# A two-layer kernel with fused attention: longest-unused PSUM bank, and a softmax one step further ahead in the first four tiles

## The chip, the cores and the metric

The kernel runs on one core of a Trainium2 chip (trn2). The metric is the device time of one launch in microseconds, and less is better. The time given for a kernel is the median of several runs.

## The reference

The input is x of 1024 tokens by 256 values, batch 1, and two layers follow each other. Each layer scales and shifts a layer norm by values made from a small condition vector, runs an attention-like block, adds it with a gate, and does the same with a feed-forward block.

```
layer 0: x += ga * mamba2(ln(x)*(1+ca)+sa)        # projection, conv, chunked scan, gate, projection
         x += gb * moe(ln(x)*(1+cb)+sb)           # 8 experts, top 1, capacity 128, and a shared expert
layer 1: qkv = h @ w_qkv.T; q, gate: 16 heads x 128; k, v: 4 heads x 128
         q, k = rope(layernorm(q)), rope(layernorm(k))
         attn = softmax(causal(q @ k.T / sqrt(128)))
         x += ga * ((attn @ v) * sigmoid(gate)) @ w_o.T
         hid = silu(h @ w_gate) * (h @ w_up)      # 1024 wide
         x += gb * (keep the 2 largest of each 4 of hid) @ w_down
```

## The kernel before, in words

Layer 0 runs from the start to about 226 us of the profiled span and is not touched. Layer 1 works on 8 tiles of 128 tokens with 16 heads each, 128 pairs of tile and head in all. A pair has a number n = 16 * tile + head. Scores of a pair in tile i have (i + 1) * 128 keys, so a row has 128 keys in tile 0, 512 in tile 3 and 1024 in tile 7. To keep precision, probabilities, q, k, v and the weights are each split into two float16 halves, a high one and a low one (the remainder), and a product is three matmuls.

The order of all engines is written out by hand. layer1_steps makes a list of steps: one opening entry (FIRST), then the steps n from -4 to 127, then the end (TAIL). Every engine walks the same list. In step n it does its part of the softmax chain for a pair some steps ahead, and the side work that BESIDE lists for n modulo 16: projections of the next tile (qp, v, gate), the output projection of the tile before (wo), and the feed-forward of earlier tiles (gu, sparse, hsT, down). LEAD adds work for the first steps. Semaphores alone tie the engines together; no engine does its list out of order.

The softmax chain of a pair n has these links:

- TensorE, `scores(n)`, in step n-4 ahead of the step's side work: q times k into the score slot S0 or S1 by n modulo 2, then a mask matmul (mask_h). It waits until the slot's last user has been read, which is the exponential of pair n-2, and, for a head that begins a group of four, for the turned q (and k) of that group.
- VectorE, `row_max(n)` (L1666), step n-4, behind the side work listed under A.
- ScalarE, `exponential(n)` (L1219) and `scale_sum(n)` (L1224), step n-3, ahead of the side work. It reads the score slot, frees it, and writes the row `pr[n % 2]`. It waits for the maximum and for the low half of pair n-2.
- VectorE, `invert_sum(n)` (L1671), step n-3, behind the A work and just ahead of that step's row_max, which is of pair n+1.
- ScalarE, `split_hi(n)` (L1230), step n-3, behind the side work. It waits for the reciprocal and until the DMA transpose of pair n-2, which reads the same row of `ph`, has landed. It writes the high half.
- VectorE, `split_lo(n)` (L1675), step n-2, at the step's start. It waits for the high half and writes the low half.
- SyncE, `turn_p(n)` (L637), step n-2: one DMA transpose of both halves into PT, which has three buffers. SyncE also issues the transposes of q and k (L648), two for each group, in its side work.
- TensorE, `values(n)`, step n, behind the side work: waits for that transpose and multiplies with v.

All matmuls of `mm` are at L682. A q or k group passes through TensorE (qp), ScalarE (square, L1280), VectorE (turn, L1723 and L1724; L1724 frees the bank), GpSimd (sum, L1965), VectorE (shift, L1734), ScalarE (half, L1288), GpSimd (rest, L1970) and the two DMA transposes (L648). The turned q of a tile's first group is issued by SyncE in step 9 of the tile before, behind that step's turn_p. down is read by VectorE at L1797.

The 8 banks of PSUM are shared out by `layer1_jobs` ahead of time. The score slots S0 and S1 take two banks each once rows are longer than 512 keys (bank 0 with X0's bank 1, bank 2 with X1's bank 3); O0 and X0 hold outputs; M0, M1 and M2, and X1 while WIDE holds, take side work. A job of side work gets the slot `slots[turns % len(slots)]`, where `turns` counts all jobs of side work. There are six slots for the first twelve jobs, then three, four from step -1 to step 55 (WIDE), then three again, and special sets in the last steps. A job waits until the last user of its slot has been read (`claim`). The sequence around the change of sets, as step: job, slot, is

```
53: qp(4,0) M2, h4T(2) X1    54: down(1) M0         56: qp(4,1) M0, gu(2,0) M1
57: gate(3,2) M2, gu(2,1) M0    58: gu(2,2) M1, v(4) M2    59: qp(4,2) M0
```

In step 57 TensorE does scores of pair 61, gate(3,2), gu(2,1), values of pair 57, in this order; in step 58 scores of pair 62, gu(2,2), v(4), values of pair 58. In step 11 it does scores of pair 15, qp(1,2) and values of pair 11, and in step 12 it begins with the scores of pair 16.

Of the kernel before, what the change touches and what calls it, by code (L numbers as in the profile page):

```python
# [179 lines left out]
S_AHEAD, EXP_AHEAD, LO_AHEAD, PV_AHEAD = 4, 3, 2, 0  # L180
# [3 lines left out]
def layer1_steps():  # L184
# [4 lines left out]
    for n in range(-S_AHEAD, NHEADS):  # L189
# [35 lines left out]


# [12 lines left out]
WIDE = range(-1, 3 * HQ + 8)  # L239
# [3 lines left out]
def layer1_jobs(steps):  # L243
    jobs = []
    turns = 0
    for n, works in steps:
        if n is not None and live(n + S_AHEAD):
            jobs.append((("S", *head(n + S_AHEAD)), f"S{(n + S_AHEAD) % 2}"))
        for at, work in enumerate(works.get("PE", ())):
# [5 lines left out]
            jobs.append((work[:2] if work[0] in ("wo", "down") else work, slots[turns % len(slots)]))  # L255
            turns += 1
# [6 lines left out]
def build(nc, consts_d, tables_d, vectors_d, x_d, W_in_d, W_out_d, Wg_d, W1_d, W3_d, W2_d, sw1_d,  # L263
# [4 lines left out]
    with ctx:  # L268
# [128 lines left out]
        pr = two(T)  # L397
        ph_words = r.take(2 * T)
        ph = ph_words.bitcast(F16).rearrange("p (b n) -> p b n", b=2)
        PT_words = r.take(3 * T)  # L400
# [156 lines left out]
        def _(sp):  # L557
# [72 lines left out]
            def turn_p(n):  # L630
# [6 lines left out]
                sp.dma_start_transpose(PT[:, b, 0:2 * (i + 1), :], ph[:, n % 2, 0:2 * keys(n)]).then_inc(p_turned[b], 16)  # L637
# [32 lines left out]
        def _(pe):  # L670
# [367 lines left out]
            for n, works in steps:  # L1038
                if n is not None and live(n + S_AHEAD):
                    scores(n + S_AHEAD)  # L1040
                for work in works.get("PE", ()):
                    beside_pe(work)
                if n is not None and live(n + PV_AHEAD):
                    values(n + PV_AHEAD)
# [4 lines left out]
        def _(eng):  # L1049
# [163 lines left out]
            def exponential(n):  # L1213
# [3 lines left out]
                if n >= 2:  # L1217
                    eng.wait_ge(p_lo, n - 1)
                ac(pr[:, n % 2, 0:keys(n)], bank(("S", i, h))[:, 0:keys(n)], ACT.Exp, bias=nmax[:, n % 4:n % 4 + 1],  # L1219
# [6 lines left out]
            def split_hi(n):  # L1226
                eng.wait_ge(rinv_ready, n + 1)
                if n >= 2:
                    p_landed(eng, n - 2)
                ac(ph[:, n % 2, 0:keys(n)], pr[:, n % 2, 0:keys(n)], ACT.Copy,  # L1230
# [90 lines left out]
            for n, works in steps:  # L1321
                if n is not None and live(n + EXP_AHEAD):
                    exponential(n + EXP_AHEAD)
                    scale_sum(n + EXP_AHEAD)
                for work in works.get("ACT", ()):
                    beside_act(work)
                if n is not None and live(n + EXP_AHEAD):
                    split_hi(n + EXP_AHEAD)
# [3 lines left out]
        def _(eng):  # L1332
# [340 lines left out]
            def split_lo(n):  # L1673
                eng.wait_ge(p_hi, n + 1)
                stt(ph[:, n % 2, keys(n):2 * keys(n)], pr[:, n % 2, 0:keys(n)], rinv[:, n % 4:n % 4 + 1],  # L1675
                    ph[:, n % 2, 0:keys(n)], ALU.mult, ALU.subtract).then_inc(p_lo, 1)
# [124 lines left out]
            for n, works in steps:  # L1801
# [6 lines left out]
                if n is not None and live(n + EXP_AHEAD):  # L1808
                    invert_sum(n + EXP_AHEAD)
                if n is not None and live(n + S_AHEAD):  # L1810
# [226 lines left out]
```

## Time and profile before

| what | value |
|---|---|
| median of 3 runs | 750.96 us (749.64 to 755.05) |
| the profiled execution, its own time | 754.39 us |
| its span, first to last instruction | 752.6 us |
| TensorE busy | 662.1 us, 88% |
| VectorE busy | 566.4 us, 75% |
| ScalarE busy | 448.4 us, 60% |
| GpSimd busy | 308.6 us, 41% |
| mean granted TensorE clock | 0.959 |

The profile is one execution. Names: PE is TensorE's matmuls and PEld its weight loads, DVE is VectorE, ACT is ScalarE, POOL is GpSimd, SPq is the DMA queue that SyncE fills. A busy share says how full an engine is, not whether it sets the time; that is read from what each engine waited for. The granted clock is the share of the full 2.4 GHz that TensorE was given; 0.5 is its lower level, 1.2 GHz.

### The profile page before, as it was taken

How to read it: one execution, taken by the hardware profiler on the slowest of the kernel's cores; microseconds unless marked ns; L12 is line 12 of the kernel's file. 1: busy time of each engine (PE TensorE's matmuls, PEld its weight loads, DVE VectorE, ACT ScalarE, POOL GpSimd, SP SyncE). 2: the span in 40 equal slices, each digit the busy share in tenths (PEclk: the TensorE clock that was granted, in tenths of full speed). 3: DMA queues.
4: the chain of work that ended last, by engine and by line, in shares of the span. 5: the costliest groups of instructions: out<-in, count | busy, mean ns of one | idle time of the engine just before them, and what ended most of it. 6: DMA issues, size and time to landing. Idle time of an engine off the chain costs nothing.

```text
span 752.6 us, 14824 instructions
## 1 busy us (share of the span) xinstructions
PE 662.1 (88%) x5082; PEld 472.5 (63%) x5082; DVE 566.4 (75%) x1221; ACT 448.4 (60%) x1214; POOL 308.6 (41%) x395
## 2 busy tenths in 40 slices
PE   5999998998777768889989799989999999999977
PEld 4546666688334546557656567757766776687654
DVE  4687776737456885789889778878987997997635
ACT  2765552333236666775774866766877687767611
POOL 2005775600486445447437426435542642320000
PEclk9989999699998989999999989999999999999999
DMA  9202800744215444444446544646575565656610
GB/s 322 80 1 83 308 1 17 257 140 143 74 42 107 127 128 102 101 75 79 94 95 84 105 78 99 120 92 126 100 141 119 99 145 120 147 130 140 133 25 15
DMA packets 220459, 82.67 MB, mean 110 GB/s; under 512 B 197377, under 2 KB 214629, under 8 KB 220384
## 3 DMA queue, kind: packets, MB, share of 16 engines
q1 hardware_dynamic: 218464, 78.62, 45.6%
q0 software_dynamic: 768, 2.06, 0.9%
q10 hardware_dynamic: 1152, 1.05, 0.4%
q8 instruction: 41, 0.67, 0.4%
q14 instruction: 34, 0.28, 0.1%
HBM read 29.30 MB, written 4.19 MB: 45 GB/s over the span
## 4 chain that ended last, share of the span: by engine, by line
PE 43%; DVE 17%; issue 11%; DMA 10%; ACT 9%; POOL 7%; SPq 3%; ACTq 0%; DVEq 0%; POOLq 0%
PE psum L682 41%; DMA arena<-arena 6%; DVE arena L1666 2%; ACT arena L1219 2%; DVE arena L1724 2%; DVE arena L1675 1%; SPq L648 1%; DMA arena<-dtb 1%; POOL arena L1965 1%; ACT arena L1230 1%; DVE arena L1734 1%; DVE arena L1683 1%; DMA x<-in_x 1%; SPq L637 1%; ACT arena L1280 1%
## 5 line engine op out<-in xcount | busy, mean ns | idle before, releaser
L682 PE MATMUL psum<-arena 128*128 128x128 f16 (+6 forms) x4598 | 613.4, 292 | 67.4 <-ACT arena L1219 20.6
L682 PEld LDWEIGHTS psum<-arena 128*128 128x128 f16 (+2 forms) x4598 | 417.8, 122 | 233.1 <-issue 72.9
L1230 ACT ACTIVATE arena<-arena 128x128 f16<-128x128 f32 (+7 forms) x128 | 99.5, 777 | 112.9 <-DVE arena L1671 85.8
L1675 DVE SCALAR_TENSOR_TENSOR arena<-arena 128x128 f16<-128x128 f32 (+7 forms) x128 | 115.2, 900 | 39.6 <-ACT arena L1230 38.3
L1666 DVE TENSOR_REDUCE arena<-psum 128x1 f32<-128x128 f32 (+7 forms) x128 | 94.9, 742 | 17.5 <-PE psum L682 17.3
L1219 ACT ACTIVATE arena<-psum,arena 128x128 f32<-128x128 f32 (+7 forms) x128 | 94.2, 736 | 12.5 <-DVE arena L1666 12.3
L1837 POOL TENSOR_SCALAR ln_t<-ln_mv 128x1 f32<-128x1 f32 (+1 forms) x28 | 7.7, 274 | 95.6 <-DVE ln_mv L1357 94.4
L1280 ACT ACTIVATE arena<-psum 128x128 f32<-128x128 f32 x160 | 41.6, 275 | 5.1 <-PE psum L682 5.1
L1970 POOL TENSOR_TENSOR dtb<-arena,route 128x512 f16<-128x512 f32 x21 | 24.8, 1179 | 48.1 <-ACT route L1288 48.1
L1965 POOL TENSOR_TENSOR arena<-arena 128x512 f32<-128x512 f32 x24 | 38.4, 1600 | 10.2 <-DVE arena L1724 9.7
L1839 POOL TENSOR_TENSOR arena<-arena,half_neg 128x4 f32<-128x4 f32 x40 | 41.1, 1029 | 3.3
L1970 POOL TENSOR_TENSOR dtb<-g_row,route 128x512 f16<-128x512 f32 x16 | 18.8, 1178 | 48.4 <-ACT route L1288 48.4
L1734 DVE SCALAR_TENSOR_TENSOR arena<-arena 128x128 f32<-128x128 f32 x96 | 29.8, 371 | 8.2 <-issue 5.7
L1280 ACT ACTIVATION_READ_ACCUMULATOR arena<-psum 128x1 f32 x160 | 33.1, 207 | 0.0
L1837 POOL TENSOR_SCALAR arena<-arena 128x4 f32<-128x4 f32 x40 | 8.3, 207 | 60.0 <-ACT arena L1280 59.9
L1183 ACT ACTIVATE arena<-arena 128x512 f16<-128x512 f32 x20 | 11.7, 623 | 32.2 <-DVE arena L1612 22.6
L682 PE MATMUL psum<-mask_h,ident_h 128*128 128x128 bf16 x128 | 28.7, 224 | 0.0
L1224 ACT ACTIVATE arena<-arena 128x1 f32<-128x1 f32 x128 | 26.0, 203 | 4.0
L1916 POOL DMA_INDIRECT arena<-expert_outputs,slot_u x8 | 8.3, 1042 | 48.2 <-DVE arena L1632 46.5
L1401 DVE SCALAR_TENSOR_TENSOR arena<-arena,vectors 128x512 f32<-128x512 f32 x30 | 22.5, 768 | 6.4 <-ACT arena L1082 5.7
L1724 DVE TENSOR_TENSOR arena<-psum,arena 128x512 f32<-128x512 f32 x40 | 27.2, 681 | 0.0
L1965 POOL TENSOR_TENSOR g_row<-g_row,arena 128x512 f32<-128x512 f32 x16 | 23.3, 1455 | 7.2 <-DVE arena L1724 7.0
(195 smaller groups left out, 816.6 us busy)
## 6 DMA issues: line engine op xcount, KB each, us to landing
arena<-in_W SPq DMA_DIRECT2D x16, 352.0 KB, 7.9
arena<-in_wqkv SPq DMA_DIRECT2D x20, 256.0 KB, 2.9
arena<-arena SPq DMA_TRANSPOSE x134, 3.2
arena<-in_W SPq DMA_DIRECT2D x8, 256.0 KB, 4.9
arena<-in_wo SPq DMA_DIRECT2D x8, 256.0 KB, 3.1
arena<-in_wmod SPq DMA_DIRECT2D x3, 512.0 KB, 5.9
arena<-in_W_in SPq DMA_DIRECT2D x1, 1156.0 KB, 9.7
x<-in_x SPq DMA_DIRECT2D x2, 512.0 KB, 5.6
```

What stands on the lines that cost most here:

```text
L682: return nc.tensor.matmul(out, lhsT=lhsT, rhs=rhs, start=start, stop=stop)
L1219: ac(pr[:, n % 2, 0:keys(n)], bank(("S", i, h))[:, 0:keys(n)], ACT.Exp, bias=nmax[:, n % 4:n % 4 + 1], accum_out=rsum[:, n % 4:n % 4 + 1]) ...
L1224: ac(rsum_sc[:, n % 4:n % 4 + 1], rsum[:, n % 4:n % 4 + 1], ACT.Copy, scale=1.0 / P_SCALE).then_inc(rsum_scaled, 1)
L1230: ac(ph[:, n % 2, 0:keys(n)], pr[:, n % 2, 0:keys(n)], ACT.Copy, scale=rinv[:, n % 4:n % 4 + 1]).then_inc(p_hi, 1)
L1280: last = ac(rope_of(r_no, 1)[:, a, :], ps[:, a * P:(a + 1) * P], ACT.Square, accum_out=q_ss[:, r_no % 2, a:a + 1])
L1666: nc.vector.reduce_max(nmax[:, n % 4:n % 4 + 1], bank(("S", i, h))[:, 0:keys(n)], AX_X, negate=True).then_inc(maxed, 1)
L1675: stt(ph[:, n % 2, keys(n):2 * keys(n)], pr[:, n % 2, 0:keys(n)], rinv[:, n % 4:n % 4 + 1], ph[:, n % 2, 0:keys(n)], ALU.mult, ALU.subtrac ...
L1724: tt(t2.rearrange("p h (r d) -> p h r d", r=2), by_head(ps).rearrange("p h (r d) -> p h r d", r=2)[:, :, ::-1, :], table(rope_S[:, qk, :]) ...
L1734: last = stt(t[:, a, :], t[:, a, :], q_rs[:, b, a:a + 1], rope_E[:, qk, :], ALU.mult, ALU.add)
L1839: return tt(out, tmp, half_neg[:, 0:n], ALU.pow)
L1965: tt(t1, t1, t2, ALU.add).then_inc(rope_sum, 1)
L1970: tt(lo, rope_of(r_no, 0), hi, ALU.subtract).then_inc(qk_lo, 1)
```

## The change

Three things change in layer 1.

First, a job of side work takes, of the slots allowed to it, the one whose last use lies longest ago in the order of jobs (slots never used come first), and WIDE reaches three steps further, to step 58.

Second, the scores of pair n+5 and the exponential and sum of pair n+4 are made in step n while these pairs are below 64 (tiles 0 to 3), one step earlier than before; from pair 64 on they are made at the old distance, so that step 59 has no scores and step 60 no exponential. `due` says which pair is due. The steps begin at -5. The row maximum moves with the scores and the reciprocal with the exponential. The high half stays at step n-3 of its pair, but for pairs below 64 it stands ahead of ScalarE's side work and behind the exponential of the next pair.

Third, for pairs below 64, whose rows have at most 512 keys, the same memory of `pr` and `ph` is cut into four rows in place of two. The exponential then waits for the low half of pair n-4 and the high half for the landed transpose of pair n-4. Pairs 64 and 65, the first with long rows, wait for the two short rows that lie under each.

```diff
@@ -177,7 +177,9 @@
     "POOL": [("rstd", "ln4", LAST), ("h4T", LAST)],
     "SP": [("store", BEFORE_LAST), ("store", LAST)],
 }
-S_AHEAD, EXP_AHEAD, LO_AHEAD, PV_AHEAD = 4, 3, 2, 0
+SHORT = 4 * HQ
+S_AHEAD, EXP_AHEAD = (5, 4), (4, 3)
+HI_AHEAD, LO_AHEAD, PV_AHEAD = 3, 2, 0
 TILE_AT = {"stats": 2, "norm": 2, "rstd": 2}
 
 
@@ -186,7 +188,7 @@
 
 
     steps = [(None, FIRST)]
-    for n in range(-S_AHEAD, NHEADS):
+    for n in range(-S_AHEAD[0], NHEADS):
         t, h = divmod(n, HQ)
         works = {}
         for eng, placed in (BESIDE[h] if n >= 0 else {}).items():
@@ -223,6 +225,14 @@
     return n is not None and 0 <= n < NHEADS
 
 
+def due(n, ahead):
+
+    if n is not None and 0 <= n + ahead[0] < SHORT:
+        return n + ahead[0]
+    if n is not None and SHORT <= n + ahead[1] < NHEADS:
+        return n + ahead[1]
+
+
 
 
 
@@ -236,24 +246,26 @@
 CENTRED = (8, 0, 1, 2, 3)
 MAIN_SLOTS = ("M0", "M1", "M2")
 WIDE_SLOTS = ("M0", "M1", "M2", "X1")
-WIDE = range(-1, 3 * HQ + 8)
+WIDE = range(-1, 3 * HQ + 11)
 ALL_SLOTS = ("M0", "M1", "M2", "O0", "S0", "S1")
 
 
 def layer1_jobs(steps):
     jobs = []
-    turns = 0
+    used_at = {}
     for n, works in steps:
-        if n is not None and live(n + S_AHEAD):
-            jobs.append((("S", *head(n + S_AHEAD)), f"S{(n + S_AHEAD) % 2}"))
+        scored = due(n, S_AHEAD)
+        if scored is not None:
+            jobs.append((("S", *head(scored)), f"S{scored % 2}"))
         for at, work in enumerate(works.get("PE", ())):
             slots = ALL_SLOTS if n is None and at < 12 else WIDE_SLOTS if n in WIDE else MAIN_SLOTS
             if work[0] in ("wo", "down") and len(work) > 2 and work[2]:
                 continue
             if n is not None and n >= NHEADS + min(LAST_WO) - HQ:
                 slots = ("M2",) if work[0] == "wo" else ("M0", "M1") if n < NHEADS else ("M0", "M1", "S0", "S1")
-            jobs.append((work[:2] if work[0] in ("wo", "down") else work, slots[turns % len(slots)]))
-            turns += 1
+            slot = min(slots, key=lambda s: used_at.get(s, -1))
+            used_at[slot] = len(jobs)
+            jobs.append((work[:2] if work[0] in ("wo", "down") else work, slot))
         if n is not None and live(n + PV_AHEAD) and (n + PV_AHEAD) % 4 == 0:
             group = (n + PV_AHEAD) // 4
             jobs.append((("O", *divmod(group, 4)), "X0" if group < 14 and group % 2 else "O0"))
@@ -394,9 +406,12 @@
         v = v_words.bitcast(F16).rearrange("p (i v n) -> p i v n", i=NT, v=2)
         ffn_staged = [v_words[:, 2 * 512:3 * 512], v_words[:, 3 * 512:4 * 512]]
         qT = r.take(HQ * P).bitcast(F16).rearrange("p (v h t) -> p v h t", v=2, h=HQ)
-        pr = two(T)
+        pr_words = r.take(2 * T)
+        pr = pr_words.rearrange("p (b n) -> p b n", b=2)
+        pr_of = lambda n: pr_words.rearrange("p (b n) -> p b n", b=4)[:, n % 4] if n < SHORT else pr[:, n % 2]
         ph_words = r.take(2 * T)
         ph = ph_words.bitcast(F16).rearrange("p (b n) -> p b n", b=2)
+        ph_of = lambda n: ph_words.bitcast(F16).rearrange("p (b n) -> p b n", b=4)[:, n % 4] if n < SHORT else ph[:, n % 2]
         PT_words = r.take(3 * T)
         PT = PT_words.bitcast(F16).rearrange("p (b j t) -> p b j t", b=3, j=2 * NT)
         cmp_last = PT_words[:, 0:T].bitcast(BF16).rearrange("p (v c g) -> p v c g", v=2, c=8)
@@ -634,7 +649,7 @@
                 elif n == 1:
                     turned(sp, 2)
                 sp.wait_ge(p_lo, n + 1)
-                sp.dma_start_transpose(PT[:, b, 0:2 * (i + 1), :], ph[:, n % 2, 0:2 * keys(n)]).then_inc(p_turned[b], 16)
+                sp.dma_start_transpose(PT[:, b, 0:2 * (i + 1), :], ph_of(n)[:, 0:2 * keys(n)]).then_inc(p_turned[b], 16)
 
             def turn_qk(work):
                 _, i, c = work
@@ -1036,8 +1051,9 @@
                     last.then_inc(is_filled(work), 1)
 
             for n, works in steps:
-                if n is not None and live(n + S_AHEAD):
-                    scores(n + S_AHEAD)
+                scored = due(n, S_AHEAD)
+                if scored is not None:
+                    scores(scored)
                 for work in works.get("PE", ()):
                     beside_pe(work)
                 if n is not None and live(n + PV_AHEAD):
@@ -1214,9 +1230,11 @@
                 i, h = head(n)
                 eng.wait_ge(maxed, n + 1)
                 landed(eng, ("S", i, h))
-                if n >= 2:
+                if n >= SHORT:
                     eng.wait_ge(p_lo, n - 1)
-                ac(pr[:, n % 2, 0:keys(n)], bank(("S", i, h))[:, 0:keys(n)], ACT.Exp, bias=nmax[:, n % 4:n % 4 + 1],
+                elif n >= 4:
+                    eng.wait_ge(p_lo, n - 3)
+                ac(pr_of(n)[:, 0:keys(n)], bank(("S", i, h))[:, 0:keys(n)], ACT.Exp, bias=nmax[:, n % 4:n % 4 + 1],
                    accum_out=rsum[:, n % 4:n % 4 + 1]).then_inc(is_drained(("S", i, h)), 1)
 
             def scale_sum(n):
@@ -1225,9 +1243,14 @@
 
             def split_hi(n):
                 eng.wait_ge(rinv_ready, n + 1)
-                if n >= 2:
+                if SHORT <= n < SHORT + 2:
+                    p_landed(eng, 2 * n - SHORT - 4)
+                    p_landed(eng, 2 * n - SHORT - 3)
+                elif n >= SHORT:
                     p_landed(eng, n - 2)
-                ac(ph[:, n % 2, 0:keys(n)], pr[:, n % 2, 0:keys(n)], ACT.Copy,
+                elif n >= 4:
+                    p_landed(eng, n - 4)
+                ac(ph_of(n)[:, 0:keys(n)], pr_of(n)[:, 0:keys(n)], ACT.Copy,
                    scale=rinv[:, n % 4:n % 4 + 1]).then_inc(p_hi, 1)
 
             def beside_act(work):
@@ -1319,13 +1342,17 @@
                     ac(hsT_of(i)[:, 4 * g:4 * g + 4, :], ps.rearrange("p (h t) -> p h t", h=4), ACT.Copy).then_inc(is_drained(work), 1)
 
             for n, works in steps:
-                if n is not None and live(n + EXP_AHEAD):
-                    exponential(n + EXP_AHEAD)
-                    scale_sum(n + EXP_AHEAD)
+                powered = due(n, EXP_AHEAD)
+                if powered is not None:
+                    exponential(powered)
+                    scale_sum(powered)
+                halved = n + HI_AHEAD if n is not None else None
+                if live(halved) and halved < SHORT:
+                    split_hi(halved)
                 for work in works.get("ACT", ()):
                     beside_act(work)
-                if n is not None and live(n + EXP_AHEAD):
-                    split_hi(n + EXP_AHEAD)
+                if live(halved) and halved >= SHORT:
+                    split_hi(halved)
 
 
         @block.vector
@@ -1672,8 +1699,8 @@
 
             def split_lo(n):
                 eng.wait_ge(p_hi, n + 1)
-                stt(ph[:, n % 2, keys(n):2 * keys(n)], pr[:, n % 2, 0:keys(n)], rinv[:, n % 4:n % 4 + 1],
-                    ph[:, n % 2, 0:keys(n)], ALU.mult, ALU.subtract).then_inc(p_lo, 1)
+                stt(ph_of(n)[:, keys(n):2 * keys(n)], pr_of(n)[:, 0:keys(n)], rinv[:, n % 4:n % 4 + 1],
+                    ph_of(n)[:, 0:keys(n)], ALU.mult, ALU.subtract).then_inc(p_lo, 1)
 
             def gated(i, g):
                 job = ("O", i, g)
@@ -1805,10 +1832,11 @@
                     gated((n - 1) // HQ, (n - 1) % HQ // 4)
                 for work in works.get("A", ()):
                     beside_dve(work)
-                if n is not None and live(n + EXP_AHEAD):
-                    invert_sum(n + EXP_AHEAD)
-                if n is not None and live(n + S_AHEAD):
-                    row_max(n + S_AHEAD)
+                powered, scored = due(n, EXP_AHEAD), due(n, S_AHEAD)
+                if powered is not None:
+                    invert_sum(powered)
+                if scored is not None:
+                    row_max(scored)
                 for work in works.get("B", ()):
                     beside_dve(work)
 
```

## Rows read from the trace of the kernel before

**Rows 1.** Page, busy time of each engine.
```profile
PE 662.1 (88%) x5082; PEld 472.5 (63%) x5082; DVE 566.4 (75%) x1221; ACT 448.4 (60%) x1214; POOL 308.6 (41%) x395
```

**Rows 2.** Windows: length, busy of PE PEld DVE ACT POOL, clock, DMA share, GB/s.
```profile
226.00:276.00 50.00, 33.38 (x252) 22.70 (x250) 37.73 (x99) 33.36 (x123) 27.26 (x36) 0.87 0.50 120
276.00:326.00 50.00, 41.62 (x330) 30.12 (x329) 38.09 (x98) 34.25 (x127) 25.56 (x36) 0.89 0.45 101
326.00:426.00 100.00, 89.22 (x776) 64.37 (x774) 85.06 (x193) 69.12 (x228) 53.62 (x66) 1.00 0.50 87
426.00:446.00 20.00, 16.73 (x127) 9.85 (x124) 13.97 (x31) 12.67 (x40) 6.41 (x9) 0.83 0.48 86
446.00:700.00 254.00, 243.60 (x2363) 180.66 (x2361) 219.97 (x395) 184.58 (x455) 101.96 (x115) 1.00 0.60 122
```

**Rows 3.** Waits (total, times, longest) in 226:276, then 276:326, then 326:426.
```profile
PE psum L682 <- ACT arena L1219: 7.1, 8, 2.3
PE psum L682 <- DMA arena<-arena: 5.5, 5, 2.5
...
DVE arena L1675 <- ACT arena L1230: 2.8, 3, 1.3
...
PE psum L682 <- ACT arena L1219: 5.1, 4, 2.4
PE psum L682 <- DMA arena<-arena: 2.3, 3, 1.3
...
PE psum L682 <- ACT arena L1219: 6.6, 5, 3.0
PE psum L682 <- DMA arena<-arena: 2.5, 2, 1.7
```

**Rows 4.** Waits of ScalarE and VectorE in 226:446.
```profile
ACT arena L1230 <- DVE arena L1671: 33.0, 22, 4.1
ACT arena L1230 <- DMA arena<-arena: 17.4, 11, 4.4
...
ACT arena L1219 <- DVE arena L1666: 3.6, 4, 1.6
...
DVE arena L1675 <- ACT arena L1230: 20.1, 22, 3.2
```

**Rows 5.** Timeline around step 57: start, duration, engine, line, operation, [idle before].
```profile
422.07 0.42 DVE L1797 SCALAR_TENSOR_TENSOR xtmp<-psum,g_row 128x256 f32<-128x256 f32 x1
...
426.76 1.50 PE L682 MATMUL psum<-arena 128*128 128x128 f16 x24
...
430.71 0.68 DVE L1724 TENSOR_TENSOR arena<-psum,arena 128x512 f32<-128x512 f32 x1
...
431.53 5.28 PE L682 MATMUL psum<-arena 128*128 128x512 f16 x21 [3.27 <-DVE arena L1724]
```

**Rows 6.** Windows before and behind that wait, columns as in rows 2.
```profile
428.00:430.00 2.00, 0.27 (x5) 0.09 (x2) 1.82 (x6) 1.75 (x11) 1.13 (x3) 1.00 0.50 133
...
430.00:438.00 8.00, 6.47 (x27) 3.23 (x28) 4.18 (x10) 3.12 (x7) 2.91 (x4) 0.57 0.46 99
```

**Rows 7.** Timeline around the longest wait for an exponential, steps 45 to 48.
```profile
384.55 0.72 ACT L1230 ACTIVATE arena<-arena 128x512 f16<-128x512 f32 x1 [1.16 <-DVE arena L1671]
...
389.39 0.73 ACT L1230 ACTIVATE arena<-arena 128x512 f16<-128x512 f32 x1
...
390.85 0.82 PE L682 MATMUL psum<-arena 128*128 128x512 f16 x3 [3.02 <-ACT arena L1219]
```

**Rows 8.** Timeline around the scores of pairs 15 and 16.
```profile
268.58 0.34 PE L682 MATMUL psum<-arena 128*128 128x128 f16 x3 [0.36 <-ACT arena L1219]
...
269.57 1.19 SPq L648 DMA_TRANSPOSE arena<-route  x1
...
270.81 1.26 SPq L648 DMA_TRANSPOSE arena<-dtb  x1
...
273.40 0.60 PE L682 MATMUL psum<-arena 128*128 128x256 f16 x3 [2.95 <-DMA arena<-dtb]
```

## The prediction

> **What bounds the kernel now.** I read the page first, then a table by stage, then the waits of each engine inside the stages that the diff touches, and last the time line around the longest of those waits. TensorE is busy 662.1 of 752.6 us [rows 1], so only its idle time and its slow clock can be won. The table by stage [rows 2] shows where these are. From 446 to 700 us (tiles 4 to 7) TensorE is busy 243.60 of 254 us at full clock: hardly anything to win, and the diff changes only bank names there. From 226 to 446 us (tiles 0 to 3) it is busy 33.38 of 50, 41.62 of 50, 89.22 of 100 and 16.73 of 20 us: 39.1 us idle, with granted clocks of 0.87, 0.89, 1.00 and 0.83. The reader should see in [rows 3] what these waits are: TensorE waited 7.1 + 5.1 + 6.6 = 18.8 us for the exponential at L1219 (it frees the score bank) and 5.5 + 2.3 + 2.5 = 10.3 us for transposed probabilities or q/k. Behind them ScalarE and VectorE wait for each other [rows 4]: ScalarE's high half (L1230) 33.0 us for the reciprocal (L1671) and 17.4 us for an earlier transpose that still reads its buffer, VectorE's low half (L1675) 20.1 us for the high half.
>
> **Part 1, the banks.** While the same slots stay in use, "longest ago" and the old counter give the same distance between two users of a bank; I wrote both orders out by hand from the step table. They differ where the set of slots changes. At step 56 the old counter falls from four slots to three in a bad phase: ("gu",2,1) of step 57 gets M0, used two jobs before by ("qp",4,1) of step 56. That is the row of 3.27 us in [rows 5]: TensorE's previous matmuls end at 428.26 and the next start at 431.53, when the rotation L1724 (430.71 + 0.68) has drained the bank. With the change ("gu",2,1) gets X1, last used by ("down",1), which VectorE had read by 422.49 [rows 5]. The next claim of the bank of ("qp",4,1) is then ("gu",2,2), one step later. Between lie the 21 matmuls that took 5.28 us at half clock, so an estimated 2.64 at full: TensorE comes to it at 430.9, the bank is free at 431.4, and 0.5 us of waiting at most is left. So 3.27 - 0.5 = 2.8 us go for certain if nothing else is late. The wait was also followed by a slow stretch: the granted clock from 430 to 438 us was 0.57 [rows 6], and TensorE was busy almost throughout after the wait. The lost part is 8 x 0.43 = 3.4 us. Term A lies between 2.8 and 6.2; I take 5.0, nearer the upper end, because from 428 to 430 us, right before, the clock was still 1.00 [rows 6]. The stage around it has room: ScalarE and VectorE, 12.67 and 13.97 us busy of 20 [rows 2], wait for TensorE after it.
>
> The rule that bears on this is in the Trainium skill, "TensorE: Matmul & The Clock Gate", section "What's actually happening": the array's clock is low by default and activity raises it, so an avoided pause also gives back the slow stretch behind it. By the rule term A would be 6.2; by the wait alone 2.8. The full clock before the pause and 0.57 behind it agree with the rule.
>
> The three more wide steps cost nothing: X1's last job, at step 57, is drained two steps before the score of head (4,1) at step 61 needs that bank. At the start X1 is now the first choice in place of the last, and in the last tile gate(7,3) waits for gu(6,2) instead of wo(7) right behind it; both sit in stretches without a wait for a bank. I price each at 0, with 0.3 either way.
>
> **Part 2, softmax one step ahead in tiles 0 to 3.** No matmul, activation or vector instruction is added or removed; each is as long as before. What moves: the scores of head n+5 instead of n+4, exponential and sum n+4 instead of n+3; the high half stays at n+3, but stands before ScalarE's other work of the step instead of behind it, and its reciprocal was made a step before. Four rows in place of two replace "transpose n-2 has landed" by "n-4". So two waits vanish: L1230 for L1671 and L1230 for DMA. The DMA one is real: four rows take it away. The other only moves. The exponential of step n must still wait for the row maximum that VectorE makes in step n-1 behind its other work, and before the change the high half waited at the same place of VectorE's order for the reciprocal, which ends just ahead of that maximum. What is gained is that the high half's own time (0.73 us at 512 keys) no longer stands between ScalarE's side work and the exponential that frees the bank.
>
> Worked on the longest case [rows 7]: TensorE waited 3.02 us until 390.85 for an exponential. Ahead of it stood the side work of step 46 and the high half of 389.39 (0.73 us); ScalarE had lost 1.16 us for the reciprocal just before (384.55). 0.73 + 1.16 = 1.9 us of 3.02 go, 63 percent; the side work itself stays. In tiles 1 to 3 the waits for exponentials are 5.1 + 6.6 = 11.7 us and for transposes 2.3 + 2.5 = 4.8 [rows 3]. Low halves come earlier by what VectorE waited for them, so I let half of the transposes' waits go: 2.4. Of the first I take 55 percent: 6.4. Together 8.8. Not all of it stays won: VectorE is busy 85.06 of 100 us in tiles 2 and 3 [rows 2], and will more often be the one that is late. Term B: 6.0. Its ends are 0 (the waits only change their name) and 16.5 (all of them go). In these stages the clock loss is 50 x 0.11 = 5.5 us between 276 and 326 us; if a third of the pauses goes, about a quarter of that comes back. Term C: 1.5, with ends 0 and 5.5.
>
> Tile 0 is another matter. Its end is the wait of 2.95 us at 273.40 for the turned q of tile 1 [rows 8], whose transposes were issued at 269.57 and 270.81, behind VectorE's step 9. Scores of head 16 now stand in step 11, not 12. VectorE gets to step 9 earlier by what it waited for high halves, 2.8 us [rows 3]; but TensorE, once released, has step 11's other work still before it, which took from 268.8 to about 270.5 (up to 273.40 - 2.95), 1.7 us, and the half step after. Term D: 2.8 - 2.3 = 0.5, with ends -3 and 4 (the part of 7.1 + 5.5 us of waits that the q chain doesn't hold). The other first heads of a group have more room in the step table: the turned q or k that they need is issued three or more steps ahead. That of each tile's head 0 is now issued two steps ahead, and only before head 16 does TensorE already wait for it.
>
> The last costs: at step 59 no score and at step 60 no exponential is made, which returns the lead of one step. The total work is the same, so I cost it at 0. The queue of SyncE issues the same transposes in the same order; only the data come sooner. Nothing is added to GpSimd.
>
> **The sum.** A 5.0 + B 6.0 + C 1.5 + D 0.5 = 13.0 us. The profiled execution took 754.39 us (span 752.6 and 1.8 around it), so it would take 741.4. The median of the runs shown is 750.96, 3.4 lower; taking the same sum from it gives 738.0 us, which is my forecast.
>
> **Rivals.** (1) Only the banks pay. For it: the wait for the reciprocal has a twin in the wait for the maximum at the same place of VectorE's order, and VectorE is at 85 percent. Against: buffers waited on for 17.4 us are truly freed. Gain 3 to 7: 746. (2) The new plan moves no wait off the path: another bank or turn is late behind ("gu",2,1) and ScalarE's lead is used up by its side work. Gain 0 to 2: 750. Against it: the emptied X1 is free 6 us before it is asked for. (3) The early scores block TensorE: it takes its matmuls in order, so scores of head 16 that wait for the turned q hold up step 11's projection and values. The q was there at 273.40; TensorE stood at step 11's scores at 268.58 [rows 8]. The pause grows from 2.95 to 4.8 us, the slow stretch behind it costs what it did at 430 us, 3.4, step 11's 2.3 us are then done late, and for head 20, next in that order, I allow 1: 8.6 us lost. It decides if the q chain isn't quicker and A and B return under half: 750.96 + 8.6 - 3 = 757, slower. (4) More goes than I think: B and C both near their upper ends, gain 20 to 25: 728.
>
> The Trainium skill, same page, section "What overlaps and what doesn't", says of matmuls that they start and end strictly in program order. That is the rule against this change and gives rival 3; the trace agrees, since no matmul started between 270.5 and 273.40 although step 12's side work stood behind the blocked scores.
>
> **How the numbers follow.** The main case (gain 8 to 20 us) gets 0.61, rival 1 0.20, rival 2 0.07, rival 3 0.05, rival 4 0.07. About 1 percent, 7.5 us, is what a measurement of this kernel can tell from no change. Faster by more: main case and rival 4, 0.68. Within: rivals 1 and 2, 0.27. Slower: 0.05. The range from 728.5 to 750.5 leaves out rival 3, part of rival 2 and the far end of rival 4.
>
> **What would show it.** Right: no wait of 3 us for L1724 near 430 us and a clock near 1 behind it; waits of L1230 for DMA gone in tiles 0 to 3; VectorE's waits of L1675 for L1230 mostly gone there; TensorE's 18.8 us for L1219 down to about 10; L1219 waiting more for L1666 than its 3.6 us. Tile 4 should start 11 to 15 us sooner and the stretch behind it be as long as before. Wrong: TensorE waits for L1219 near 18 us again (rival 1), or a pause of 5 us ahead of head 16 (rival 3), or the lead gained by tile 4 lost again behind it.

## The result, and the profile after

| | kernel before | with the change |
|---|---|---|
| median of 5 runs | 753.31 us (749.64 to 755.05) | 746.56 us (743.69 to 747.05) |
| profiled execution, span | 754.39 us, 752.6 us | 743.69 us, 741.9 us |

The ratio is 0.990, with a 95% interval of 0.9865 to 0.9935. The change is faster by 6.75 us, not by the 13.0 of the forecast. The two profiled executions lie further apart, 10.7 us: that of the change was the fastest of its five. With five runs the kernel before also stands at 753.31, not at 750.96 as in the three that the prediction had. In two later comparisons the change took 746.22 against 753.45 us and 745.63 against 754.14.

The windows of the kernel with the change, columns as in [rows 2]; the stages end earlier, since the kernel is ahead:

```profile
226.00:276.00 50.00, 33.37 (x261) 22.99 (x259) 40.09 (x107) 35.31 (x136) 26.89 (x37) 0.86 0.48 122
276.00:326.00 50.00, 41.45 (x330) 29.02 (x328) 36.31 (x94) 33.47 (x126) 26.06 (x35) 0.90 0.43 93
326.00:415.00 89.00, 82.97 (x737) 61.45 (x736) 81.49 (x184) 65.72 (x214) 53.41 (x65) 1.00 0.52 95
415.00:436.00 21.00, 20.52 (x199) 13.30 (x197) 18.93 (x42) 13.86 (x44) 9.80 (x11) 1.00 0.52 108
436.00:689.00 253.00, 241.45 (x2315) 178.57 (x2313) 216.91 (x390) 182.27 (x451) 100.15 (x114) 0.99 0.60 121
```

Against [rows 2], the stretch around step 57 went from 3.3 us idle at clock 0.83 to 0.5 us idle at 1.00. The first two stages kept their clock loss: 50 x 0.13 + 50 x 0.11 = 12.0 us before, 50 x 0.14 + 50 x 0.10 = 12.0 after. The late stage fell from a clock of 1.00 to 0.99.

Its waits between 226 and 446 us, which answer to [rows 3] and [rows 4] (L1237 is the exponential, L1693 the maximum, L1253 the high half, L1698 the reciprocal, L1702 the low half, L1751 the rotation's last read):

```profile
ACT arena L1237 <- DVE arena L1693: 47.0, 40, 4.5
...
PE psum L697 <- ACT arena L1237: 15.7, 11, 2.5
...
PE psum L697 <- DMA arena<-arena: 7.8, 8, 1.4
PE psum L697 <- DMA arena<-dtb: 6.6, 3, 5.0
...
DVE arena L1702 <- ACT arena L1253: 2.6, 1, 2.6
...
ACT arena L1253 <- DVE arena L1698: 2.2, 2, 1.4
...
PE psum L697 <- DVE arena L1751: 1.4, 3, 1.0
```

Three things stand out. ScalarE's 17.4 us of waits for landed transposes are gone. Its 33.0 us for the reciprocal fell to 2.2, but 47.0 us for the maximum stand in their place, where 3.6 stood before. And TensorE, whose idle time and slow clock alone count, still waits 15.7 us for exponentials (18.8 before), 7.8 for probabilities (10.3) and 6.6 for turned q and k (3.0). In tiles 1 to 3, where the prediction priced these waits, they are, from 276 to 326 and from 326 to 415 us:

```profile
PE psum L697 <- ACT arena L1237: 5.1, 3, 2.5
PE psum L697 <- DMA arena<-arena: 1.4, 2, 0.8
...
PE psum L697 <- ACT arena L1237: 3.5, 2, 1.9
PE psum L697 <- DMA arena<-arena: 1.5, 2, 1.0
```

So 11.7 us for exponentials became 8.6, and 4.8 for probabilities became 2.9.

How far the kernel has come is best read from the mask matmul that ends each pair's scores. It must be taken at the same place of TensorE's order. Step 56 begins with the scores of pair 60 in the kernel before and with those of pair 61 in the change, which is one step further ahead; the scores of pair 64 stand in step 60 and those of pair 80 in step 76 in both. For pairs 0, 60, 64 and 80 in the kernel before, and 0, 61, 64 and 80 in the change:

```profile
227.80 0.22 PE L682 MATMUL psum<-mask_h,ident_h 128*128 128x128 bf16 x1
...
422.75 0.22 PE L682 MATMUL psum<-mask_h,ident_h 128*128 128x128 bf16 x1
...
443.84 0.22 PE L682 MATMUL psum<-mask_h,ident_h 128*128 128x128 bf16 x1
...
506.72 0.22 PE L682 MATMUL psum<-mask_h,ident_h 128*128 128x128 bf16 x1
```

```profile
226.05 0.22 PE L697 MATMUL psum<-mask_h,ident_h 128*128 128x128 bf16 x1
...
415.90 0.22 PE L697 MATMUL psum<-mask_h,ident_h 128*128 128x128 bf16 x1
...
430.30 0.22 PE L697 MATMUL psum<-mask_h,ident_h 128*128 128x128 bf16 x1
...
495.90 0.22 PE L697 MATMUL psum<-mask_h,ident_h 128*128 128x128 bf16 x1
```

From such starts comes the table below, for the kernels of this study that the argument needs; each line is one profile. Pair 0 itself began between 225.9 and 232.2 us in the profiles, though nothing ahead of it was changed, so the stretches behind it are the cleaner measure.

| kernel (us) | pair 0 to step 56 | step 56 to 60 | pair 0 to step 60 | step 60 to 76 | step 76 to the end |
|---|---|---|---|---|---|
| before | 195.0 | 21.1 | 216.0 | 62.9 | 245.9 |
| the change | 189.9 | 14.4 | 204.3 | 65.6 | 246.0 |
| e5 the change again | 189.0 | 14.6 | 203.6 | 66.0 | 247.2 |
| e15 the change again | 189.0 | 14.4 | 203.4 | 66.2 | 247.2 |
| e1 banks alone | 194.0 | 15.5 | 209.6 | 63.0 | 246.1 |
| e2 softmax part alone | 189.5 | 17.3 | 206.7 | 62.7 | 246.2 |
| e3 longest use ago, WIDE as before | 194.0 | 19.9 | 213.8 | 62.9 | 247.7 |
| e4 four rows alone | 190.7 | 16.6 | 207.3 | 64.4 | 246.0 |
| e6 four rows and banks | 189.0 | 14.8 | 203.8 | 64.7 | 246.3 |
| e12 the change, jobs swapped | 191.8 | 14.1 | 205.8 | 62.1 | 243.4 |
| e14 rows, banks, jobs swapped | 189.5 | 14.8 | 204.2 | 60.9 | 243.4 |

Up to step 60 the change won 11.8 us in its profile (216.04 against 204.25); from there to step 76 it gave 2.7 back, 3.1 and 3.3 in its other two profiles.

### The profile page after: what moved, and what is told of

It is laid out like the page before. It is cut to its first block, busy times and chain, and to the rows that moved or that the text cites. A ratio compares the mean times of both kernels' runs of the same rounds, so it can differ in the third digit from the quotient of the medians.

```text
span 741.9 us, 14821 instructions
## 1 busy us (share of the span) xinstructions
PE 658.9 (89%) x5082; PEld 471.1 (64%) x5082; DVE 565.8 (76%) x1221; ACT 447.4 (60%) x1214; POOL 310.9 (42%) x395
## 4 chain that ended last, share of the span: by engine, by line
PE 26%; DVE 16%; ACT 9%; issue 8%; DMA 4%; POOL 4%; SPq 1%; DVEq 0%; ACTq 0%; POOLq 0%
PE psum L697 25%; DMA arena<-arena 3%; DVE arena L1693 3%; ACT arena L1237 3%; DVE arena L1702 2%; DVE arena L1751 2%; DMA arena<-dtb 2%; ACT arena L1303 1%; DVE arena L1710 1%; ACT arena L1253 1%; POOL g_row L1993 1%; DVE arena L1817 1%; DVE arena L1761 1%; DVE g_row L1761 1%; DVE arena L1785 1%
## 5 line engine op out<-in xcount | busy, mean ns | idle before, releaser
L1253 ACT ACTIVATE arena<-arena 128x128 f16<-128x128 f32 (+7 forms) x128 | 98.4, 769 | 64.2 <-DVE arena L1698 52.9
L1237 ACT ACTIVATE arena<-psum,arena 128x128 f32<-128x128 f32 (+7 forms) x128 | 94.9, 741 | 57.1 <-DVE arena L1693 56.8
L1702 DVE SCALAR_TENSOR_TENSOR arena<-arena 128x128 f16<-128x128 f32 (+7 forms) x128 | 113.3, 885 | 19.6 <-ACT arena L1253 18.4
L1693 DVE TENSOR_REDUCE arena<-psum 128x1 f32<-128x128 f32 (+7 forms) x128 | 95.1, 743 | 17.7 <-PE psum L697 17.6
L1865 POOL TENSOR_SCALAR arena<-arena 128x4 f32<-128x4 f32 x40 | 8.2, 205 | 62.7 <-ACT arena L1303 62.5
L1199 ACT ACTIVATE arena<-arena 128x512 f16<-128x512 f32 x20 | 11.7, 623 | 32.2 <-DVE arena L1639 22.6
L1751 DVE TENSOR_TENSOR arena<-psum,arena 128x512 f32<-128x512 f32 x40 | 27.3, 682 | 0.0
L1710 DVE SCALAR_TENSOR_TENSOR arena<-arena,psum 128x512 f32<-128x512 f32 x32 | 21.8, 682 | 6.6 <-PE psum L697 6.6
```

The lines of the kernel that those rows point to most:

```text
L1237: ac(pr_of(n)[:, 0:keys(n)], bank(("S", i, h))[:, 0:keys(n)], ACT.Exp, bias=nmax[:, n % 4:n % 4 + 1], accum_out=rsum[:, n % 4:n % 4 + 1]). ...
L1253: ac(ph_of(n)[:, 0:keys(n)], pr_of(n)[:, 0:keys(n)], ACT.Copy, scale=rinv[:, n % 4:n % 4 + 1]).then_inc(p_hi, 1)
L1693: nc.vector.reduce_max(nmax[:, n % 4:n % 4 + 1], bank(("S", i, h))[:, 0:keys(n)], AX_X, negate=True).then_inc(maxed, 1)
L1702: stt(ph_of(n)[:, keys(n):2 * keys(n)], pr_of(n)[:, 0:keys(n)], rinv[:, n % 4:n % 4 + 1], ph_of(n)[:, 0:keys(n)], ALU.mult, ALU.subtract). ...
L1710: stt(cols, cols, 1.0, by_head(bank(job)), ALU.add, ALU.mult).then_inc(is_drained(job), 1)
L1751: tt(t2.rearrange("p h (r d) -> p h r d", r=2), by_head(ps).rearrange("p h (r d) -> p h r d", r=2)[:, :, ::-1, :], table(rope_S[:, qk, :]) ...
```

## The experiments

**e1, e2: the two parts alone.** e1 is the kernel before with the new choice of slot and the longer WIDE; e2 is the change without these.

```diff
-WIDE = range(-1, 3 * HQ + 8)
+WIDE = range(-1, 3 * HQ + 11)
...
-jobs.append((..., slots[turns % len(slots)]))
-turns += 1
+slot = min(slots, key=lambda s: used_at.get(s, -1))
+used_at[slot] = len(jobs)
+jobs.append((..., slot))
```

> Banks alone: the slot of longest use ago and WIDE to step 58, softmax as before. Theory 1 (most of the measured gain is the bank wait and the slow stretch behind it): 5 to 7 us faster than before, ratio 0.991 to 0.993, and the wait of about 3.3 us for L1724 near 430 us is gone with the clock near 1 behind it. Theory 2 (the banks give little, because another wait takes the place, and the softmax gives the rest): at most 3 us faster. The prediction's term A was 5.0 with ends 2.8 and 6.2.

> Softmax part alone: lead of one step and four rows in tiles 0 to 3, banks by the old counter and WIDE to step 55. Theory 1: at most 3 us faster, since ScalarE's wait for the reciprocal turns into one for the maximum and the pause ahead of pair 16 grows from 2.95 to about 5 us; the wait for L1751 (the rotation) near 425 us is there as before. Theory 2: 4 to 8 us faster (the prediction's B, C and D were 8.0 together).

Measured, against 753.77 us before: e1 749.93 us, ratio 0.996 (0.9933 to 0.9987); e2 746.09 us, ratio 0.9908 (0.9871 to 0.9945). e1's gain of 3.8 us lies between the two theories. In its profile the wait of 3.27 us is gone (0.59 us is left, for L1725 at 429.39 us) and the clock from 424 to 432 us is 1.00. But my first theory after the result, that the banks were most of the gain, fell: the softmax part alone is as fast as the whole change. Its timeline shows a part of why. The same wait that cost 3.27 us in [rows 5] is there, and so are the 21 matmuls behind it:

```profile
424.49 2.77 PE L696 MATMUL psum<-arena 128*128 128x512 f16 x21 [3.05 <-DVE arena L1750]
```

```profile
420.00:428.00 8.00, 4.95 (x52) 3.28 (x50) 5.67 (x14) 4.78 (x18) 4.54 (x6) 1.00 0.63 108
...
422.00:424.00 2.00, 0.00 (x0) 0.00 (x0) 2.00 (x5) 1.52 (x9) 1.78 (x3) 1.00 0.72 176
```

(The second fence has the window around it and one inside the wait, columns as in [rows 2].) The matmuls took 2.77 us, not 5.28: the clock stayed at 1.00. The wait is still there, the slow stretch behind it isn't. So in its profile either part is without the slow stretch, and together they can save it only once (whether e2 loses it for good or by chance, one profile can't tell; the last section comes back to it). By the medians the two parts would add up to 11.5 us; the change brought 6.75 to 8.5 in its three comparisons.

**e3: the choice of slot without the longer WIDE.** The WIDE line of the diff above is left out.

> Longest use ago alone, WIDE to step 55 as before. By the order of jobs gu(2,1) of step 57 still gets the bank of qp(4,1), two jobs before it. Theory 1 (it is the X1 of the three more steps that takes the wait away): no change, within 1 us, with the wait of about 3 us still there. Rival (the order of choice does it): 5 us faster.

Measured 754.14 us, ratio 1.0008 (0.9987 to 1.0028), with the wait in place:

```profile
430.86 4.44 PE L683 MATMUL psum<-arena 128*128 128x512 f16 x21 [3.26 <-DVE arena L1725]
```

With e1, where it is gone, this shows that it is the slot X1 in step 57 that takes the wait away. The longer WIDE with the old counter wasn't run.

**e4, e11: the rows alone.** The order of before, with four short rows; in e11 only `ph` has four.

```diff
-                if n >= 2:
+                if SHORT <= n < SHORT + 2:
+                    p_landed(eng, 2 * n - SHORT - 4)
+                    p_landed(eng, 2 * n - SHORT - 3)
+                elif n >= SHORT:
                     p_landed(eng, n - 2)
+                elif n >= 4:
+                    p_landed(eng, n - 4)
```

> Four short rows alone, with the order of before (scores 4, exponentials 3 ahead, high half behind the side work) and the old banks. Theory 1 (freed buffers take away ScalarE's 17.4 us of waits for DMA, but these mostly end on VectorE's place of the reciprocal anyway): 0 to 2 us faster, waits of L1230's line for DMA gone in tiles 0 to 3. Theory 2 (the rows are what pays in the softmax part): as fast as the softmax part alone.

> Four short rows for the high and low halves (ph) alone, two rows for the exponentials (pr), old banks and old order. Theory 3 (what pays is that the high half no longer waits for the transpose of pair n-2): as fast as four rows of both, 743 to 746. Rival (the exponential's earlier release counts too): 2 us or more slower than that.

Measured: e4 744.41 us against 753.77, ratio 0.9891 (0.984 to 0.9942); e11 748.08 against 754.79, ratio 0.9905 (0.9872 to 0.9939). The high half's waits for landed transposes are gone in both. Theory 1 had 0 to 2 us; the rows alone bring what the whole change brings. In the profiles they bring 4.3 of the 5.1 us that the change won up to step 56. In e4's, TensorE's wait in step 57 is still there but only 1.68 us long, and the 21 matmuls behind it take 2.77 us. Whether `pr` needs four rows as well the two intervals can't tell.

**e8: the step of lead alone.** The change with two rows, the waits of before and the banks of before.

> The step of lead alone, with the two rows of before and the old banks. Theory 3 (rows pay, lead does not): within 2 us of the kernel before, waits of ScalarE for a landed transpose back at 10 us or more. Rival (lead and rows are two ways to the same gain): 5 to 8 us faster.

Measured 789.93 us, ratio 1.0484 (1.0446 to 1.0523): 36 us slower, which neither theory had. Its waits between 224 and 446 us (L1234 is the exponential, L1694 the low half):

```profile
PE psum L696 <- ACT arena L1234: 51.8, 27, 5.2
```

```profile
ACT arena L1234 <- DVE arena L1694: 82.4, 49, 3.9
```

With two rows the exponential of pair n+4 waits in step n for the low half of pair n+2, which VectorE makes in the same step, and everything behind it on ScalarE waits too. The waits of the high half for a landed transpose did not come back to 10 us; they are 3.6. With two rows the lead is a loss.

**e5, e6: the change again, and rows and banks without the lead.**

> The change itself, unaltered, timed beside the next three. It took 746.56 us where the kernel before took 753.31. Theory 3 (rows and banks mend the same stretch, and the step of lead adds nothing): 744 to 748. Rival (the parts add up: 3 to 4 us of the banks and 8 to 9 of rows and lead): 741 to 742.

> Four short rows and the new bank rule with WIDE to step 58, order of before (no step of lead). Theory 3: as fast as the change or up to 3 us faster, 742 to 746, since the lead brings only the longer pause ahead of pair 16. Rival (the lead pays its share): 2 to 5 us slower than the change.

Measured against 753.45 us: e5 746.22, ratio 0.9891 (0.9854 to 0.9928); e6 744.89, ratio 0.988 (0.9844 to 0.9917). The rival, that the lead pays 2 to 5 us, is not seen. The profiles agree: rows and banks without the lead are at step 56 after 189.0 us, the change after 189.0 to 189.9.

**e7: scores of pair 16 late.** They move from the start of step 11 to its end.

```diff
                 for work in works.get("PE", ()):
                     beside_pe(work)
                 if n is not None and live(n + PV_AHEAD):
                     values(n + PV_AHEAD)
+                if scored == HQ:
+                    scores(scored)
```

> The change, but the scores of pair 16 stand at the end of step 11, behind its side work and values, in place of at its start. If the pause of 5.0 us ahead of them costs what rival 3 of the prediction said (1.7 us of side work and values done late), it is 1.5 to 3 us faster than the change, and TensorE's wait there falls to about 3 us. If the turned q of tile 1 sets the time of that stretch anyway, no change within 1 us.

The pause in the change and, in the second fence, in e7:

```profile
270.26 0.80 PE L697 MATMUL psum<-arena 128*128 128x256 f16 x3 [5.03 <-DMA arena<-dtb]
```

```profile
270.13 0.49 PE L699 MATMUL psum<-arena 128*128 128x256 f16 x3 [2.57 <-DMA arena<-dtb]
```

The pause halves, but pair 16 starts at the same moment: the turned q sets it. From pair 0 to the start of step 12 e7 took 44.9 us and the change 48.4, but to the start of step 16 they took 58.8 and 58.7: the work done late in the change is made up within four steps. The median was 742.77 us, ratio 0.9855 (0.9812 to 0.9898), 3.4 us below e5; the profile shows no place where these could be saved, and the intervals overlap.

**e9: maximum ahead of VectorE's A work, for short pairs.**

```diff
+                if scored is not None and scored < SHORT:
+                    row_max(scored)
                 for work in works.get("A", ()):
                     beside_dve(work)
...
-                if scored is not None:
+                if scored is not None and scored >= SHORT:
                     row_max(scored)
```

> The change with VectorE's row maximum of the short pairs ahead of the step's A work in place of behind it. In the change ScalarE's exponential waited 47.0 us for that maximum between 224 and 446 us, where before its high half had waited 33.0 us for the reciprocal. Theory 4 (the lead brings nothing because its wait ends at the same place of VectorE's order): that wait falls below 20 us, TensorE's wait for exponentials falls from about 15 to under 9 us, and the kernel is 3 to 8 us faster than the change. Rival (VectorE is itself full there, or the side work of ScalarE is what TensorE waits for): within 2 us of the change.

Measured 743.6 us against 754.79, ratio 0.9859 (0.9817 to 0.9901). Waits of the exponential for the maximum and of TensorE for the exponential, between 224 and 446 us:

```profile
ACT arena L1237 <- DVE arena L1693: 33.5, 34, 2.2
```

```profile
PE psum L697 <- ACT arena L1237: 11.3, 9, 2.0
```

The waits fall, though not as far as expected (33.5 in place of under 20, 11.3 in place of under 9), and 2.6 us between the medians of e5 and e9 are within their intervals.

**e10: e7 and e9 together.**

> Both of the last two: scores of pair 16 at the end of step 11, and the maximum ahead of the A work for short pairs but 16. Theory 4: as e9_max_early or up to 2 us faster, 737 to 742. The late scores of pair 16 by themselves moved the profiled pair 16 by only 0.3 us, so most of the 3.4 us between those two medians is expected to be scatter of the runs.

Measured 742.66 us, ratio 0.9847 (0.9809 to 0.9885), just above the 737 to 742 that were expected.

**e12 to e15: where 2.7 us were given back.** In tile 4 there are three slots, and gu(3,1) of step 73 takes the bank of qp(5,1) of step 72. The same wait in the kernel before, and in the change with its window behind it:

```profile
496.31 3.11 PE L682 MATMUL psum<-arena 128*128 128x512 f16 x27 [2.56 <-DVE arena L1724]
```

```profile
483.83 4.77 PE L697 MATMUL psum<-arena 128*128 128x512 f16 x27 [2.48 <-DVE arena L1751]
```

```profile
484.00:486.00 2.00, 2.00 (x6) 0.74 (x5) 0.48 (x1) 0.15 (x1) 1.60 (x2) 0.51 0.60 121
486.00:488.00 2.00, 2.00 (x18) 1.66 (x17) 1.08 (x3) 0.47 (x1) 0.00 (x0) 0.63 0.05 11
```

The wait is as long as before, but the same 27 matmuls take 4.77 us in place of 3.11: 1.7 us of slow clock that the kernel before didn't have here. Another 0.6 us was lost at the start of tile 4, at 442 us, where TensorE waited 1.64 us for an exponential and 0.99 in the kernel before. e12 takes the wait away by one swap; e13 has it on top of e10, e14 on top of e6; e15 is the change again.

```diff
-    8: {"PE": [("qp", 1, 1), ("gu", -1, 0)],
+    8: {"PE": [("gu", -1, 0), ("qp", 1, 1)],
```

> The change, with the job gu(-1,0) ahead of qp(1,1) in TensorE's step 8, so that with three slots gu(-1,1) takes the bank of a gu job and not the one that the rotation still has to read. Theory 5 (what the change won up to pair 64 is partly given back in tile 4, at the same kind of bank wait, 2.5 us at 484 us and a slow stretch of some 1.7 us behind it): the wait of 2.5 us for L1751 is gone, the stretch from the scores of pair 64 to those of pair 80 falls from 65.6 to 61 to 63 us, and the kernel is 3 to 6 us faster than the change. Rival (another wait takes its place, the rotation being late anyway): within 1 us of the change.

> Four rows, banks and swap, without the step of lead. If the lead is worth what the profiled segments say (pairs 0 to 56: 176.7 us without it, 174.8 with it), this is about 2 us slower than e12_swap; if it is worth nothing, equal within 1 us.

> Late scores of pair 16, maximum ahead of the A work for short pairs, and the swap in step 8, all on the change. If the parts add up: 736 to 740. Otherwise as e12_swap.

> The change itself once more, beside these three: 744 to 747, and the spread of its runs as the measure for the differences. In its profile the wait for L1751 of about 2.5 us in tile 4 is there again; the slow stretch behind it may be or not, as in the profiles so far.

| kernel | median | ratio to the 754.14 us before |
|---|---|---|
| e15 the change | 745.63 us (744.46 to 747.71) | 0.9896 (0.9856 to 0.9935) |
| e12 with the swap | 741.53 us (739.31 to 742.13) | 0.983 (0.9785 to 0.9875) |
| e14 the same without the lead | 738.47 us (734.67 to 740.8) | 0.9797 (0.9749 to 0.9844) |
| e13 lead, late 16, early maximum, swap | 736.94 us (734.51 to 741.99) | 0.9784 (0.9734 to 0.9834) |

The same matmuls in e12:

```profile
486.33 3.11 PE L697 MATMUL psum<-arena 128*128 128x512 f16 x27 [0.63 <-DVE arena L1785]
```

The wait for the rotation is gone and the clock is full; steps 60 to 76 take 62.1 us, as expected. The swap stands in step 8 of every tile, so it acts on the later tiles too: from step 76 to the end e12 and e14 take 243.4 us, where the kernels of the table without the swap take 245.9 to 247.7. Against the first profile of the change e12 won 3.5 us from step 60 to 76 and 2.6 behind it. In e15's profile, as in the other two of the change, the wait in tile 4 is there again (2.94 us) and the slow stretch as well (a clock of 0.54 from 488 to 490 us).

e14 is 3.1 us faster than e12, which neither of its expectations had. The 2 us that the lead was said to be worth there came from comparing the scores of pair 56 in both kernels; these stand in step 51 with the lead and in step 52 without it. Taken at the start of step 56 the lead had won nothing. In this comparison it rather costs, though the six runs of e12 and of e14 overlap at their ends, and e13, which has the lead with the late scores of pair 16 and the early maximum, is as fast as e14. e13 and e14 beat both kernels, and the change by 7 to 9 us.

## Why the prediction was wrong

**What came as said:** the direction; the wait for L1724 near 430 us is gone and the clock behind it is 1.00; the waits of L1230 for DMA are gone; the wait for the reciprocal turned into one for the maximum; tile 4 starts 13.5 us sooner (443.84 against 430.30 us, of which 1.75 stand ahead of pair 0 already). The pause ahead of pair 16 grew to 5.03 us, where rival 3 had 4.8. TensorE's waits for exponentials fell from 18.8 not to about 10 but to 15.7 (14.1 of them ahead of tile 4), and the stretch behind tile 3 wasn't as long as before.

**The steps that failed** are term B, which was too large, and the 0 at which everything from step 59 on was priced ("which returns the lead of one step", "hardly anything to win"). The sum by stretches, against the profile of the change:

| stretch | in the sum | measured |
|---|---|---|
| pair 0 to step 56 | B 6.0 + C 1.5 + D 0.5 = 8.0 | 5.1 |
| step 56 to 60 | A 5.0 | 6.7 |
| step 60 to 76 | 0 | -2.7 |
| step 76 to the end | 0 | -0.1 |
| together | 13.0 | 9.0 |

- **B** let 55 percent of TensorE's 11.7 us of waits for exponentials in tiles 1 to 3 go, 6.4 us. 3.1 went. Of the waits for transposes 1.9 went, where B had 2.4, but 1.6 us of new waits for turned q and k came. B took 0.73 + 1.16 us out of the chain ahead of one exponential, by moving the high half. e4, e6 and e14 show that this order brings nothing measurable, or costs, once four rows have taken the waits for transposes away: the exponential now waits for the maximum instead. What pays are the rows. The prediction had seen those 17.4 us and let them count for little.
- **From step 60 on** 2.7 us were lost where the sum had 0: 1.7 by a slow clock behind a wait that had stood there before without one, and 0.6 by a longer wait for an exponential, where the step of lead is returned. In all three profiles of the change 1.7 us of clock are lost there; in those of the kernel before, e1, e2 and e3 none. It isn't the lead, since e4 and e6 lose them without it; what it is stays open. With the wait gone in e12 the slow stretch is gone too.
- **C** expected 1.5 us of clock back between 276 and 326 us. It was 0.5 (50 x 0.11 before, 50 x 0.10 after), and with the stretch ahead of it 0 (12.0 us lost before and after).
- **D** was 0.5. The scores of pair 16 came 1.2 us earlier, relative to pair 0, but they now stand in step 11; at the start of step 16 TensorE was 0.8 us ahead (58.7 against 59.5). Rival 3 is refuted in its price: e7 halves the pause and is no further at step 16.
- **A** was not too large for its stretch, but its parts weren't the banks' alone. The slow stretch of 3.4 us was counted over 8 us of which TensorE stood idle for 1.5; by the 21 matmuls it cost 2.5 us (5.28 against 2.77). And e2's profile is without it too. Step 56 to 60 became 5.5 us shorter with the banks alone, 3.8 with the softmax part, 4.5 with the rows, 6.3 with rows and banks, and 6.7 with all: such parts can't be added.

The profiles thus leave 9.0 us of the 13.0 (8.0 and 8.1 in the other two of the change). The rest down to the measured 6.75 has no place in the kernel: of the 10.7 us between the two profiled executions 1.75 lie ahead of pair 0, and that of the change was 2.9 us below its median and that of the kernel before 1.1 above. The forecast also started from 750.96 us, 2.4 below the median of five runs. The same 13.0 from there would be 740.3, still 6.3 us too fast. Rival 1 (746 us) came nearest in time, but by luck: its reason was that only the banks pay, and it is the rows that do.

**Open:** how much the banks add to the rows. The profiles say 3.5 us up to step 60 (207.3 against 203.8), the medians of e4 and e6 nothing (744.41 against 744.89 us, in different comparisons). Why the lead costs 3 us in e14's comparison isn't settled either. The profiles put 2.3 us of it ahead of step 56, where e12 has a granted clock of 0.91 from 386 to 406 us and e14 of 1.00, and 1.2 behind step 60, where the wait for an exponential is 1.6 us against 1.0.

## What to carry to other kernels

Before adding the gains of two edits, ask for each what is left of it once the other is made; here more rows in the same memory gave by themselves what the whole change gave. Where an engine waits for a buffer that a late reader still holds, try more buffers alone before the order of work is changed around them. A stage that isn't touched can still lose time when the one ahead of it gets faster: look at the waits that stand there already. One swap of two jobs was worth 4 us on top of the change; on the kernel before it wasn't run. And when two kernels do the same work in a different order, compare them at the same place of the order: a landmark that had itself moved by one step made the lead look 2 us better than it was.

## What the runs showed of the hardware

A pause of TensorE doesn't always cost a slow stretch behind it. After 3.27 us of waiting at 431 us the granted clock over 8 us was 0.57, which is mostly the lower level of 1.2 GHz; after 3.05 us at the same instruction in e2 it was 1.00. The same 21 matmuls took 5.28 and 2.77 us, and 4.44 us after 3.26 us of waiting in e3. At another instruction the same 27 matmuls took 3.11 us after 2.56 us of waiting and 4.77 us after 2.48. How idle TensorE was before doesn't tell the cases apart either: in [rows 6] it was busy for 0.27 us of the 2 before the fall, in e2 for 0.00 of 2 us without a fall.

The Trainium skill, "TensorE: Matmul & The Clock Gate", section "What you observe", says of the change from the slow to the full clock that its moment varies from run to run. No run here singles that moment out; what the rows show is that the slow stretch may come or stay away at the same instruction. Term A took 2.2 of its 3.4 us as a fixed part; a chance for the whole of it would have said this better.
